# One wide comparison against a tensor in place of four narrow ones against a pointer, and bf16 products ahead of fp32 ones, in a graph network kernel

## The chip, the cores and the metric

The program runs on one core of one Trainium2 chip. The metric is the time of one execution on the device in microseconds (us). The core's engines are named as the profile names them: PE (TensorE), PEld (its weight loads), DVE (VectorE), ACT (ScalarE), POOL (GpSimd) and SP (SyncE, which only issues DMAs here).

## The reference, cut to what matters

There are 6,250 nodes with 128 features and E = 206,250 edges, sorted by `dst`.

```python
h = relu(layernorm(x))
theta = h[dst] - h[src]                              # L0, the gated layer
w = sigmoid(relu(theta @ W1 + b1) @ W2 + b2)
x = x + segment_sum(w * theta, dst) + indeg * (h @ W4 + b4)
h = relu(layernorm(x))
def gcn(h, W, b):                                    # L1, used twice
    s, d, w = edges plus one self-loop per node of weight 1
    dinv = rsqrt(segment_sum(w, d))
    return segment_sum((h @ W)[s] * (dinv[s] * w * dinv[d])[:, None], d) + b
h = relu(layernorm(gcn(h, W1, b1)) * gamma1 + beta1)
out = x + layernorm(gcn(h, W2, b2)) * gamma2 + beta2
```

## The kernel before

All engines run instruction streams written out by hand, and semaphores order them. `P` is 128.

**Prologue.** Layer norm of the nodes, the products `h @ W1` and `h @ W4`, and a table in HBM with a row `(P - b1, h)` per node. The product is also stored as three bf16 parts, `pwin_d`, whose sum is the fp32 value.

**The group loop** takes the edges in NG = 202 groups of 1,024, each in two halves (h = 0, 1) of KU = 4 chunks of 128 edges.
POOL gathers the 256-float source rows of a chunk with one indirect DMA (line 842), eight per group, into a ring of four half-group buffers `rows[u]`; before it reuses one it waits for `rows_used`.
PE forms `theta @ W1 + b1` in `apart(g, h)` (lines 1195 to 1209): for each chunk three bf16 products of a one-hot matrix `ohT` with the window `pwin` (line 1206, `h @ W1` of the destinations) and one fp32 product of the gathered rows with minus the identity (line 1208), all into `psE[h]`, one PSUM bank.
DVE applies relu and W2 with an accumulated sum per edge (`gate_sums`, line 1644), and ACT takes the sigmoid (L993), scales the rows by it (L998) and raises `rows_used`.
PE sums the scaled rows over the destinations with one-hot matrices that DVE makes (L1634, L1221).
SP loads the next groups' indices and windows in `load_group` (it waits for `rows_ready` and for `psE_ready[1]` of the group, which `apart(g, 1)` raises), and every fourth group it then loads finished sums (`sums_of`, line 619). DVE waits for these in `node_step(t, 0)` (line 1710), placed between its two halves of that group.

**The building steps.** The two later convolutions use a dense matrix instead of gathers for 38 of the 49 node tiles: tile t has a matrix S of 128 sources by 49 x 128 destinations, built from the edges of each source node.
`build_dve(at)` is the DVE part of one step, and there are 38 x 16 = 608 steps of PPS = 4 selector pairs. Each pair has a 128-wide comparison of `iota_row` with a pointer operand (line 1767) and a 98-wide comparison and multiplication with two pointer operands (line 1768).
`build_pe(at)` multiplies each pair (L1269), and `build_act` copies the result out (L1067). Tile by tile, S goes to HBM.
Steps 0 to 339 lie in the group loop from group 32 on, one behind each half group; steps 340 to 359 (TAIL = 20) follow the loop; in both, two selector buffers alternate. Steps 360 to 607 (TA = 248) use a ring of four in the `rows` buffers and are interleaved with the first convolution's dense products (`aggregate`, L1297), with the gathered tiles (POOL L862, DVE L1803, PE L1313), and with the layer norm chain of each finished tile (`conv_step`), at slots that a table gives (`STEP_OF`).
The chain's last DVE step, L1850, reads a product that PE issues in the slot before.

**Then** come the rest of the first convolution and the second, dense products with S read back from HBM.

`window_of(d)` on POOL (line 815) gathers the raw edges of tiles 2d and 2d + 1 from which `run_step` and `field_step` on DVE make the fields `f`. Its calls are spread over the group loop and the first convolution's batches.

Of the kernel before, what the change touches and what calls it, by code (L numbers as in the profile page):

```python
# [28 lines left out]
ALU = mybir.AluOpType  # L29
# [4 lines left out]
F = 128  # L34
E = 206250
P = 128
# [13 lines left out]
KU = K // U  # L50
# [23 lines left out]
HALF = P // 2  # L74
# [3 lines left out]
DTB = BUILT // 2  # L78
PPS = 4
STEPS = HALF // PPS  # L80
# [8 lines left out]
for slot in SLOTS[2 * G0:]:  # L89
    done = sum(map(len, STEP_AT.values()))  # L90
# [3 lines left out]
S1 = S0 + TAIL  # L94
# [89 lines left out]
def build_program(nc, x, src, dst, ew, c, out):  # L184
# [16 lines left out]
    with ctx:  # L201
        def sb(name, shape, dt=F32):
            return ctx.enter_context(nc.sbuf_tensor(name, shape, dt))

        def pb(name, shape, dt=F32):
            return ctx.enter_context(nc.psum_tensor(name, shape, dt))
# [38 lines left out]
        iota_row = sb("iota_row", [P, P])  # L245
# [3 lines left out]
        neg = sb("neg", [P, P])  # L249
# [37 lines left out]
        pwin = [sb(f"pwin{b}", [P, 3 * F], BF16) for b in range(2)]  # L287
        rows = [sb(f"rows{u}", [P, KU, 2 * F]) for u in range(2 * U)]
# [4 lines left out]
        diff = sb("diff", [P, KU, F])  # L293
# [45 lines left out]
        win = [flat(eqm)[:, b * 3 * P:(b + 1) * 3 * P] for b in range(2)]  # L339
        fld = [tst[b][:, 0:3, :] for b in range(2)]  # L340
        sel1 = sb("sel1", [P, PPS * (P + KEYS)])
        early_a = [diff, sel1[:, 0:PPS * P].rearrange("p (q a) -> p q a", q=PPS)]
        early_k = [flat(gated)[:, 0:PPS * KEYS].rearrange("p (q k) -> p q k", q=PPS),
                   sel1[:, PPS * P:].rearrange("p (q k) -> p q k", q=PPS)]
        late_a = [rows[r][:, :, 0:P] for r in range(RING)]
# [2 lines left out]
        def selectors(at):  # L348

            return (early_a[at % RING0], early_k[at % RING0]) if at < S1 else (late_a[at % RING], late_k[at % RING])  # L350
# [14 lines left out]
        psE = [pb(f"psE{h}", [P, KU, P]) for h in range(U)]  # L365
# [107 lines left out]
        def by_group(t):  # L473
            return t.rearrange("r (g e) -> r g e", g=GPP)
# [314 lines left out]
        def _(pool):  # L789
# [8 lines left out]
            s = nodes[0]  # L798
# [16 lines left out]
            def window_of(d):  # L815

                pool.wait_ge(win_stored_d, 48 * min(2 * (2 * d + LAG) + 1, NIT))
                pool.wait_ge(win_row_made, d + 1)
                if d > 1:
                    pool.wait_ge(turned_fields, d - 1)  # L820
                pool.indirect_dma_start(
                    out=win[d % 2].bitcast(I32), out_offset=None, in_=win_d,
                    in_offset=bass.IndirectOffsetOnAxis(ap=win_row[:, d:d + 1], axis=0)).then_inc(win_ready[d % 2], 16)

            with pool.If(windowed):
                s = passes[0]
                pool.wait_ge(tables_ready[0], 1)
                pool.iota(pair2, pattern=[[-2, P]], base=0, channel_multiplier=1, **small_ok).then_inc(iotas2, 1)
                pool.iota(node2[:, :], pattern=[[2 * P, DT]], base=0, channel_multiplier=2, **small_ok).then_inc(iotas2, 1)
                asked = 0  # L830
                for g in range(NG):
                    if g == G0 - 4 or (asked and asked < DTB and g > 3 and STEP_AT.get((g - 4, 1), range(0)).stop > 2 * STEPS * (asked - 1) + 4):
                        window_of(asked)
                        asked += 1
                    b = g % 2
                    pool.wait_ge(s["idx_ready"][b], 16 * (g // 2 + 1))
                    for h in range(U):
                        u = U * b + h
                        if g > 1:
                            pool.wait_ge(s["rows_used"][u], g // 2)  # L840
                        for j in range(KU):
                            pool.indirect_dma_start(  # L842
                                out=rows[u][:, j, :], out_offset=None, in_=tables[0],
                                in_offset=bass.IndirectOffsetOnAxis(ap=idx[b][:, h * KU + j:h * KU + j + 1], axis=0),
                            ).then_inc(s["rows_ready"][u], 16)
                for b in range(2):
                    pool.wait_ge(s["acc_done"][b], FIRST_USE)
                for n in (1, 2):
                    pool.wait_ge(tables_ready[n], 16 * NODE_TILES)
                    for i in range(NBATCH):  # L850
                        at = (n - 1) * NBATCH + i
                        u, tile_no = at % 4, at // BATCHES
                        if n == 1 and asked < DTB and BATCH1[i] >= 2 * STEPS * (asked - 1) + 12 - S1:
                            window_of(asked)
                            asked += 1
                        if at % BATCHES == 0:
                            pool.wait_ge(s["idx_ready"][tile_no % 2], 16 * FIRST_USE + 48 * (tile_no // 2 + 1))
                        if at > 3:
                            pool.wait_ge(s["rows_used"][u], FIRST_USE + at // 4)
                        for j in range(KU):  # L860
                            c = at % BATCHES * KU + j
                            pool.indirect_dma_start(  # L862
                                out=g_slot[u][:, j, :], out_offset=None, in_=tables[n],
                                in_offset=bass.IndirectOffsetOnAxis(ap=e_src[tile_no % 2][:, c:c + 1], axis=0),
                            ).then_inc(s["rows_ready"][u], 16)
            with pool.Else():
                for n in range(3):
                    s = passes[n]
# [274 lines left out]
        def _(pe):  # L1143
# [3 lines left out]
            s = nodes[0]  # L1147
# [47 lines left out]
            def apart(g, h):  # L1195

                s, b = passes[0], g % 2
                u = U * b + h
                pe.wait_ge(s["ohT_ready"][b], g // 2 + 1)
                pe.wait_ge(s["pwin_ready"][b], 16 * (g // 2 + 1))  # L1200
                if g:
                    pe.wait_ge(s["gate_done"][h], g)
                pe.wait_ge(s["rows_ready"][u], 16 * KU * (g // 2 + 1))
                for j in range(KU):
                    for part in range(3):
                        pe.matmul(psE[h][:, j, :], ohT[b][:, h * KU + j, :],  # L1206
                                  pwin[b][:, part * F:(part + 1) * F], start=(part == 0), stop=False)
                    done = pe.matmul(psE[h][:, j, :], neg[:, :], rows[u][:, j, 0:F], start=False, stop=True)  # L1208
                done.then_inc(s["psE_ready"][h], 1)

            def sum_unit(g, h):
# [146 lines left out]
            with pe.If(windowed):  # L1358
                for h in range(U):
                    apart(0, h)  # L1360
                for g in range(NG):
                    for h in range(U):
# [11 lines left out]
                        t = g // 4 - LAG  # L1374
# [14 lines left out]
            with pe.Else():  # L1389
                for n in range(3):  # L1390
                    s = passes[n]
# [12 lines left out]
        def _(dve):  # L1404
# [9 lines left out]
            s = nodes[0]  # L1414
# [82 lines left out]
            for q in range(GPP):  # L1497
                dve.tensor_scalar(by_group(relp_all)[:, q, :], by_group(dst_i)[:, q, :], basef[:, q:q + 1], None,
                                  ALU.subtract)
                done = dve.tensor_scalar(by_group(relr_all)[:, q, :].rearrange("r (j p) -> r p j", j=K),  # L1500
                                         by_group(dst_i)[:, q, :].rearrange("r (p j) -> r p j", j=K),
                                         basef[:, q:q + 1], None, ALU.subtract)
# [251 lines left out]
            def build_dve(at):  # L1754

                t, st = at // STEPS, at % STEPS
                if st == 0 and t % 2 == 0:
                    dve.wait_ge(fld_made, t // 2 + 1)
                f = fld[(t // 2) % 2]
                sel_a, sel_k = selectors(at)  # L1760
                if RING0 <= at < S1:
                    dve.wait_ge(sel_used, at - RING0 + 1)
                if at >= S1 + RING:
                    dve.wait_ge(sel_used, at - RING + 1)
                for q in range(PPS):
                    e = (t % 2) * HALF + st * PPS + q
                    dve.tensor_scalar(sel_a[:, q, :], iota_row[:, :], f[:, 0, e:e + 1], None, ALU.is_equal)  # L1767
                    done = dve.tensor_scalar(sel_k[:, q, :], iota_row[:, 0:KEYS], f[:, 1, e:e + 1], f[:, 2, e:e + 1],  # L1768
                                             ALU.is_equal, ALU.mult)
                done.then_inc(sel_made, 1)  # L1770
                if t % 2 == 0 and t // 2 + 1 < DTB and st < 4:
                    run_step(t // 2 + 1, st)
                if t % 2 and (t + 1) // 2 < DTB and st < 6:
                    field_step((t + 1) // 2, st)
# [32 lines left out]
            def conv_step(n, t, step):  # L1807

                c = conv[n]
                table = G if n == 1 else G2  # L1810
                _, pooled, i, at = DONE[n][t]
                if step == 1 and t:
                    dve.wait_ge(c["chain"], 5 * t)
# [64 lines left out]
            with dve.If(windowed):  # L1878
# [4 lines left out]
                for g in range(NG):  # L1883
                    t = g // 4 - LAG
# [37 lines left out]
            with dve.Else():  # L1922
# [6 lines left out]
                for n in range(3):  # L1929
                    s = passes[n]  # L1930
# [82 lines left out]
```

## Time and profile before

| | |
|---|---|
| median of 3 runs | 3714.09 us (3708.1 to 3719.81) |
| the profiled execution: its time | 3698.03 us |
| its span (the rows below) | 3696.0 us |
| mean granted TensorE clock | 0.932 |
| PE busy | 3047.1 us, 82% |
| PEld busy | 2940.3 us, 80% |
| DVE busy | 2574.7 us, 70% |
| POOL busy | 2361.1 us, 64% |
| ACT busy | 1199.5 us, 32% |

No engine is busy throughout, since the stages differ. The shares must be read per stage, and in each stage by what the idle time of the others ends on. An instruction's duration isn't its cost on DVE or PE, as the next one starts before it has ended; the distance from start to start is.

### The profile page before, as it was taken

The numbers are of one execution on the slowest core, as the hardware profiler recorded it, in microseconds if no ns is written. First come the engines' busy times: TensorE is split into PE (matmuls) and PEld (weight loads), VectorE is DVE, ScalarE is ACT, GpSimd is POOL, SyncE is SP. The second block draws the span as 40 slices with busy tenths as digits, with TensorE's granted clock in tenths as the row PEclk, the third lists the DMA queues.
The fourth block names the chain that finished last, engine by engine and source line by source line (L and its number), as shares of the span: only waits on it lengthen the run. The fifth ranks groups of instructions, "written<-read, shape, count | busy, mean of one in ns | idle before, by whom it ended". The sixth has DMA issues, their size and how long they took to land.

```text
span 3696.0 us, 80299 instructions
## 1 busy us (share of the span) xinstructions
PE 3047.1 (82%) x26341; PEld 2940.3 (80%) x26341; DVE 2574.7 (70%) x13043; ACT 1199.5 (32%) x3417; POOL 2361.1 (64%) x2461
## 2 busy tenths in 40 slices
PE   3566787887788878878778887988888999999998
PEld 3466677777777777777777777888888999999998
DVE  4444578888788878878788888999998333344443
ACT  3233444454445544445444543222222000000000
POOL 1577777777777777777777772444443453577775
PEclk7788899999989999999989996999999999999999
DMA  5556666777767766777667673333333777777786
GB/s 151 158 159 163 161 161 194 200 202 204 202 190 197 194 191 192 199 201 203 192 201 197 197 193 124 115 140 109 140 106 138 287 296 287 265 297 288 289 301 219
DMA packets 416392, 730.53 MB, mean 198 GB/s; under 512 B 157969, under 2 KB 295521, under 8 KB 407895
## 3 DMA queue, kind: packets, MB, share of 16 engines
q1 hardware_dynamic: 280604, 443.33, 35.3%
q0 software_dynamic: 104128, 267.61, 26.5%
q10 hardware_dynamic: 31248, 14.48, 1.4%
q8 instruction: 212, 3.47, 0.4%
q14 instruction: 200, 1.64, 0.1%
HBM read 566.75 MB, written 178.24 MB: 202 GB/s over the span
## 4 chain that ended last, share of the span: by engine, by line
POOL 27%; PE 22%; DVE 21%; issue 12%; DMA 11%; ACT 4%; SPq 2%; ACTq 0%; POOLq 0%; DVEq 0%
POOL rows L842 21%; PE psA L1297 11%; POOL V L862 6%; DVE rows L1768 5%; DMA rows<-table,idx 4%; DVE rows L1767 4%; DMA A<-sums 4%; DVE psE L1644 3%; PE psE L1208 2%; PE psE L1313 2%; ACT V L998 2%; DMA V<-table,relr 2%; PE psO L1269 2%; PE psE L1206 2%; DVE oh L1634 1%
## 5 line engine op out<-in xcount | busy, mean ns | idle before, releaser
L842 POOL DMA_INDIRECT rows<-table,idx x1616 | 1559.5, 965 | 513.9 <-issue 474.5
L862 POOL DMA_INDIRECT V<-table,relr x792 | 758.8, 958 | 546.7 <-PE psE L1313 272.6
L1208 PE MATMUL psE<-rows,neg 128*128 128x128 f32 x3232 | 764.3, 320 | 0.0
L1206 PE MATMUL psE<-pwin,ohT 128*128 128x128 bf16 x4848 | 568.9, 229 | 223.5 <-DMA rows<-table,idx 207.6
L1206 PEld LDWEIGHTS psE<-pwin,ohT 128*128 128x128 bf16 x4848 | 425.3, 104 | 274.4 <-issue 231.7
L1221 PE MATMUL psA<-V,oh 128*128 128x131 f32 x3232 | 481.0, 295 | 79.8 <-ACT V L998 72.9
L1208 PEld LDWEIGHTS psE<-rows,neg 128*128 128x128 f32 x3232 | 532.4, 207 | 0.0
L998 ACT ACTIVATE V<-rows,V 128x128 f32<-128x128 f32 x1616 | 516.9, 390 | 13.1
L1221 PEld LDWEIGHTS psA<-V,oh 128*128 128x128 f32 x3232 | 435.9, 207 | 90.1 <-issue 56.0
L1644 DVE SCALAR_TENSOR_TENSOR psE<-psE,v_w 128x128 f32<-128x128 f32 x1616 | 420.3, 320 | 117.5 <-PE psE L1208 116.0
L993 ACT ACTIVATE V<-z,b2col 128x4 f32<-128x4 f32 x404 | 121.7, 301 | 1004.5 <-DVE psE L1644 994.6
L1634 DVE TENSOR_SCALAR oh<-iota_row,relp 128x128 f32<-128x128 f32 x1616 | 342.1, 295 | 0.0
L1768 DVE TENSOR_SCALAR rows<-iota_row,tst 128x98 f32<-128x98 f32 x992 | 333.5, 337 | 0.0
L1767 DVE TENSOR_SCALAR rows<-iota_row,tst 128x128 f32<-128x128 f32 x992 | 283.3, 286 | 0.0
L1768 DVE TENSOR_SCALAR sel<-iota_row,tst 128x98 f32<-128x98 f32 x720 | 247.8, 345 | 0.0
L1768 DVE TENSOR_SCALAR gated<-iota_row,tst 128x98 f32<-128x98 f32 x720 | 246.5, 343 | 0.0
L1297 PE MATMUL psA<-G,A 128*128 128x128 f32 x1862 | 239.5, 279 | 4.7 <-DMA A<-s_d 4.7
L1297 PE MATMUL psA<-G,H 128*128 128x128 f32 x1862 | 238.1, 279 | 0.0
L1043 ACT ACTIVATE sdev<-var 128x1 f32<-128x1 f32 x98 | 19.7, 201 | 666.1 <-DVE var L1834 655.6
L1297 PEld LDWEIGHTS psA<-G,A 128*128 128x128 f32 x1862 | 223.7, 194 | 4.9 <-DMA A<-s_d 4.9
L1297 PEld LDWEIGHTS psA<-G,H 128*128 128x128 f32 x1862 | 223.2, 194 | 0.0
L1644 DVE DVE_READ_ACCUMULATOR psE<-psE,v_w 128x1 f32 x1616 | 222.6, 138 | 0.1
(190 smaller groups left out, 5033.3 us busy)
## 6 DMA issues: line engine op xcount, KB each, us to landing
A<-s_d SPq DMA_DIRECT2D x30, 3136.0 KB
H<-s_d SPq DMA_DIRECT2D x30, 3136.0 KB
relr<-relr_d SPq DMA_DIRECT2D x202, 256.0 KB
s_d<-A SPq DMA_DIRECT2D x57, 768.0 KB
s_d<-H SPq DMA_DIRECT2D x57, 768.0 KB
rows<-table,idx POOLq DMA_INDIRECT x1616
pwin<-pwin_d SPq DMA_DIRECT2D x202, 96.0 KB
s_d<-A SPq DMA_DIRECT2D x19, 832.0 KB
```

The source lines that it names most:

```text
L842: pool.indirect_dma_start(out=rows[u][:, j, :], out_offset=None, in_=tables[0], in_offset=bass.IndirectOffsetOnAxis(ap=idx[b][:, h * KU + ...
L862: pool.indirect_dma_start(out=g_slot[u][:, j, :], out_offset=None, in_=tables[n], in_offset=bass.IndirectOffsetOnAxis(ap=e_src[tile_no % 2 ...
L993: act.activation(V[b][:, h * KU:(h + 1) * KU, C_W:C_W + 1], z[h][:, :].unsqueeze(2), ACT.Sigmoid, bias=b2col[:, 0:1]).then_inc(s["sig"], 1)
L998: done = act.activation(V[b][:, jj, 0:F], rows[u][:, j, F:2 * F], ACT.Copy, scale=V[b][:, jj, C_W:C_W + 1])
L1206: pe.matmul(psE[h][:, j, :], ohT[b][:, h * KU + j, :], pwin[b][:, part * F:(part + 1) * F], start=(part == 0), stop=False)
L1208: done = pe.matmul(psE[h][:, j, :], neg[:, :], rows[u][:, j, 0:F], start=False, stop=True)
L1221: pe.matmul(psA[b][:, 0:AW], oh[b][:, jj, :], V[b][:, jj, 0:AW], start=(jj == 0), stop=False)
L1297: done = pe.matmul(psA[bank][:, 0:F], staged[:, k, :], table[:, k, :], start=(at == 0), stop=(at == NK - 1))
L1634: done = dve.tensor_scalar(oh[b][:, j, :], iota_row[:, :], relp[b][:, j:j + 1], None, ALU.is_equal)
L1644: done = dve.scalar_tensor_tensor(psE[h][:, j, :], psE[h][:, j, :], 0.0, vec["w2"][:, :], ALU.max, ALU.mult, accum_out=z[h][:, j:j + 1])
L1767: dve.tensor_scalar(sel_a[:, q, :], iota_row[:, :], f[:, 0, e:e + 1], None, ALU.is_equal)
L1768: done = dve.tensor_scalar(sel_k[:, q, :], iota_row[:, 0:KEYS], f[:, 1, e:e + 1], f[:, 2, e:e + 1], ALU.is_equal, ALU.mult)
```

## The change

In `build_dve`, the four pointer comparisons of a step (line 1767) become one `tensor_tensor` of 4 x 128 columns. Both of its inputs are broadcast: `iota_row` is repeated four times, and each of four adjacent field columns is repeated 128 times. The four two-pointer instructions then follow one another. The output buffers are the same; `diff` is only written as an access pattern.

In `apart`, the twelve bf16 products of a half group are issued first, behind the waits for `ohT`, `pwin` and the gate. The wait for the gathered rows comes after them, and the four fp32 products follow it. Only the first product of the bank carries the start flag, and only the last the stop flag.

On POOL, between the group loop and the convolutions, a loop may ask for further windows.

```diff
-        early_a = [diff, sel1[...]...]
+        early_a = [diff[:, :, :], sel1[...]...]
...
+                while asked < DTB and STEPS * (2 * asked - 1) < S1 + STEPS // 2:
+                    window_of(asked)
+                    asked += 1
...
-                pe.wait_ge(s["rows_ready"][u], 16 * KU * (g // 2 + 1))
                 for j in range(KU):
                     for part in range(3):
                         pe.matmul(psE[h][:, j, :], ohT[b][:, h * KU + j, :],
-                                  pwin[b][:, part * F:(part + 1) * F], start=(part == 0), stop=False)
-                    done = pe.matmul(psE[h][:, j, :], neg[:, :], rows[u][:, j, 0:F], start=False, stop=True)
+                                  pwin[b][:, part * F:(part + 1) * F], start=(j == 0 and part == 0), stop=False)
+                pe.wait_ge(s["rows_ready"][u], 16 * KU * (g // 2 + 1))
+                for j in range(KU):
+                    done = pe.matmul(psE[h][:, j, :], neg[:, :], rows[u][:, j, 0:F], start=False, stop=(j == KU - 1))
                 done.then_inc(s["psE_ready"][h], 1)
...
+                first = (t % 2) * HALF + st * PPS
+                dve.tensor_tensor(sel_a, iota_row[:, :].unsqueeze(1).broadcast_to([P, PPS, P]),
+                                  f[:, 0, first:first + PPS].unsqueeze(2).broadcast_to([P, PPS, P]), ALU.is_equal)
                 for q in range(PPS):
-                    e = (t % 2) * HALF + st * PPS + q
-                    dve.tensor_scalar(sel_a[:, q, :], iota_row[:, :], f[:, 0, e:e + 1], None, ALU.is_equal)
+                    e = first + q
                     done = dve.tensor_scalar(sel_k[:, q, :], iota_row[:, 0:KEYS], f[:, 1, e:e + 1], f[:, 2, e:e + 1],
                                              ALU.is_equal, ALU.mult)
```

## Rows read from the trace of the kernel before

**Rows 1.** Busy time by stage: stretch, length, five engines, clock, DMA share, GB/s.
```profile
core 0: us, PE busy (x) PEld busy (x) DVE busy (x) ACT busy (x) POOL busy (x), PEclk, DMA share, GB/s
...
480.00:2218.00 1738.00, 1396.45 (x12609) 1338.38 (x12605) 1408.99 (x7848) 845.13 (x2434) 1305.15 (x1349) 0.93 0.70 196
2218.00:2284.00 66.00, 49.80 (x276) 46.10 (x273) 49.80 (x250) 21.06 (x55) 0.95 (x1) 0.64 0.31 115
2284.00:2853.00 569.00, 501.15 (x4069) 477.80 (x4070) 552.61 (x2497) 135.18 (x316) 267.20 (x275) 0.97 0.35 122
2853.00:3696.00 843.00, 810.20 (x7161) 806.66 (x7160) 331.75 (x1251) 32.70 (x136) 498.30 (x524) 0.99 0.76 281
```

**Rows 2.** Waits in 2284 to 2853: total us, times, longest.
```profile
PE psO L1269 <- DVE rows L1768: 38.7, 50, 2.3
...
PE psN L1269 <- DVE rows L1768: 27.9, 36, 1.5
DVE Q L1850 <- PE psT L1259: 13.3, 18, 1.5
```

**Rows 3.** Groups of POOL in 480 to 2218 and in 200 to 400: busy, mean ns, idle before.
```profile
L842 POOL DMA_INDIRECT rows<-table,idx x1338 | 1294.7, 968 | 429.3 <-issue 393.0 <-ACT V L998 36.4
```
```profile
L842 POOL DMA_INDIRECT rows<-table,idx x160 | 152.5, 953 | 48.7 <-issue 46.6 <-ACT V L998 2.1
```

**Rows 4.** Waits in 480 to 2218.
```profile
DVE degs L1710 <- DMA A<-sums: 218.3, 41, 10.1
...
POOL rows L842 <- ACT V L998: 36.4, 54, 4.7
```

**Rows 5.** Timeline of DVE near 2507 us: start, duration, instructions.
```profile
2507.23 0.27 DVE L1767 TENSOR_SCALAR rows<-iota_row,tst 128x128 f32<-128x128 f32 x1
2507.43 0.31 DVE L1768 TENSOR_SCALAR rows<-iota_row,tst 128x98 f32<-128x98 f32 x1
2507.67 1.10 DVE L1803 TENSOR_SCALAR ohT<-iota_row,relr 128x128 f32<-128x128 f32 x4
2508.70 0.27 DVE L1767 TENSOR_SCALAR rows<-iota_row,tst 128x128 f32<-128x128 f32 x1
```

**Rows 6.** Timeline of DVE in the prologue.
```profile
25.94 0.69 DVE L1442 TENSOR_TENSOR tst<-psO,v_b 128x512 f32<-128x512 f32 x1 [6.16 <-PE psO L1160]
26.55 0.68 DVE L1445 CAST oh<-psO 128x512 bf16<-128x512 f32 x1
...
97.10 2.49 DVE L1500 TENSOR_SCALAR A<-G,basef 102x1024 bf16<-102x1024 int32 x1
99.19 0.91 DVE L1442 TENSOR_TENSOR tst<-psO,v_b 128x512 f32<-128x512 f32 x1
```

**Rows 7.** Timeline of PE near 1006 us.
```profile
1006.79 0.33 PE L1206 MATMUL psE<-pwin,ohT 128*128 128x128 bf16 x3 [1.39 <-DMA rows<-table,idx]
1006.95 0.44 PE L1208 MATMUL psE<-rows,neg 128*128 128x128 f32 x2
...
1008.56 1.03 PE L1269 MATMUL psO<-sel 128*128 128x98 f32 x8
1009.43 1.09 PE L1221 MATMUL psA<-V,oh 128*128 128x131 f32 x8
1010.36 0.33 PE L1206 MATMUL psE<-pwin,ohT 128*128 128x128 bf16 x3
```

**Rows 8.** The chain that ended last, near 1006 us: start, time, what.
```profile
1000.45 6.20 DMA rows<-table,idx
...
1008.45 0.29 PE psE L1208 x2
...
1010.40 4.95 DMA A<-sums
```

**Rows 9.** Timeline of POOL near 1018 and 1035 us.
```profile
1018.77 1.22 POOL L842 DMA_INDIRECT rows<-table,idx  x1 [1.05 <-ACT V L998]
...
1035.49 1.24 POOL L842 DMA_INDIRECT rows<-table,idx  x1 [0.30 <-issue]
```

More of the change, by code:

```diff
@@ L341, in build_program @@
         sel1 = sb("sel1", [P, PPS * (P + KEYS)])
-        early_a = [diff, sel1[:, 0:PPS * P].rearrange("p (q a) -> p q a", q=PPS)]
+        early_a = [diff[:, :, :], sel1[:, 0:PPS * P].rearrange("p (q a) -> p q a", q=PPS)]
         early_k = [flat(gated)[:, 0:PPS * KEYS].rearrange("p (q k) -> p q k", q=PPS),
```

## The prediction

> **What bounds the kernel now.** I read busy time by stage first, because an average over the span mixes stages with different limits [rows 1]. From 480 to 2218 us, the group loop with building steps, no engine is full: PE 1396 and DVE 1409 of 1738 us. From 2284 to 2853, the rest of the building, DVE is busy 552.6 of 569 us and PE 501. From 2853 on PE is busy 810 of 843 us; no step is built there and neither edit touches it. So the change can act in the loop, in the 66 us behind it, and in the 569 us.
>
> What ends the waits came second. In the 569 us PE waits for DVE's selectors, 38.7 + 27.9 = 66.6 us, which is nearly all of PE's 68 us of idle time; DVE waits for PE 13.3 us, of its 16 us of idle time [rows 1, 2]. DVE is the bound there, with PE 12% behind it.
>
> In the loop POOL is only 75% busy by the page, yet it is the bound: its idle time before a gather is 393.0 us of "issue" over 1284 times, a fixed 0.30 us between two gathers, and only 36.4 us in 54 waits for `rows_used` [rows 3, 4]. A gather with its gap takes 0.968 + 0.30 = 1.27 us, and 1338 of them and 11 window gathers are 1710 of the 1738 us. The rest is those 54 waits: each holds the usual 0.30, so 36.4 - 54 x 0.30 = 20 us is real. Nothing done on DVE or PE can give the loop more than these 20 us, unless it changes the gather itself.
>
> The chain of waits and the timelines show where the 20 us come from. One group in four DVE stands still for the finished sums, 218.3 us in 41 waits [rows 4]. The rows land at 1006.65 (1000.45 + 6.20), PE needs until 1008.7 for `apart`, SP then issues its loads, and the sums' DMA leaves at 1010.40 and takes 4.95 us [rows 8]. DVE's gate comes after that, ACT follows, and POOL gets its buffer at 1018.77 after a gap of 1.05 us, 0.75 more than usual [rows 9].
>
> **Step 1, the comparison on DVE.** The cost is the distance of the starts. L1767 starts at 2507.23 and L1768 at 2507.43: 0.20 us for 128 columns with a pointer. L1768 costs 0.24 [rows 5]. The four comparisons removed are 4 x 0.20 = 0.80 us a step. No 512-column fp32 instruction with two SBUF inputs stands in the trace; the nearest is L1442, 512 fp32 columns of a `tensor_tensor` from PSUM and SBUF, one input broadcast, with the next instruction 26.55 - 25.94 = 0.61 us behind it [rows 6]. Not shown is a step of zero along the innermost columns. The bound from above is the slowest row with an awkward access, L1500: 99.19 - 97.10 = 2.09 us for 1024 columns, so 1.05 us for 512. The bound from below is 512 columns with no fixed part: 0.61 us for 512 and 0.20 for 128 give 0.41 / 384 = 1.07 ns a column, so 0.55 us. I take 0.61, as a repeated element needs no more addresses than L1442's input. Gain: 0.80 - 0.61 = 0.19 us a step at most, 0.18 with a little loss from small overlaps; the ends are 0.25 and -0.25. The four L1768 then follow one another; L1803, also with two pointers, runs four in 2508.70 - 2507.67 = 1.03 us, 0.26 each at 128 columns, so 98 columns are no dearer than the 0.24 they cost now [rows 5].
>
> The Trainium skill would say otherwise: "VectorE: DVE Perf Modes" (section on the perf-mode tier table) lets an fp32 `tensor_scalar` in SBUF run at two columns a cycle and `tensor_tensor` at one, and its table of costs (section on the TRN2 errata) gives 58 cycles plus the columns over that rate at 0.96 GHz. That is an estimate of 4 x 127 = 508 ns before and 594 ns after, a loss of 0.09 us a step. The row has 0.20 and not 0.127 us for the narrow instruction, and nearly the page's figure for the wide one, so the trace decides against the loss.
>
> What a step's 0.18 us is worth depends on the stage:
> - 2284 to 2853: 248 steps x 0.18 = 44.6 us of DVE time, where DVE is the bound. PE could follow down to its 501 us, 68 us less than now [rows 1], so it doesn't catch it. But each finished tile ties DVE to a product that PE issued one slot before (18 waits, 13.3 us now [rows 2]), and a PE with less slack is late there more often. I deduct 5: **40 us**.
> - 2218 to 2284: 20 steps x 0.18 = 3.6 us; PE has 0.64 of its clock here [rows 1] and shares the path: **3 us**.
> - The loop: 340 steps x 0.18 = 61 us of DVE time, under POOL's gathers: nothing by itself. Were POOL not the bound, all of it would show.
>
> **Step 2, bf16 products ahead.** A half group's `apart` takes 1008.56 - 1006.79 = 1.77 us behind the landing of the rows, 0.44 a chunk, of which three bf16 products are 0.16 [rows 7]. Afterwards only the four fp32 products (eight records) stand behind the landing: eight such records run from 1009.43 to 1010.36, 0.93 us [rows 7]. So `psE_ready` comes 0.84 us sooner wherever the rows are last. That PE also saves 1.77 - (12 x 0.055 + 0.93) = 0.18 us a half group, by fewer changes between bf16 and fp32, is hidden, since PE is only 80% busy in the loop. The 0.84 us carries through SP's loads and the sums' DMA to the gate and POOL. Of the 54 waits with 20 us in all, many are shorter than 0.84 and vanish, and a few are longer (the longest is 4.7 [rows 4]) and only shrink: I take **14 us**, between 0 (another transfer ends last) and 20.
>
> No wait is added. Behind the moved one only PE's own stream is queued, as before, and no DMA is moved. SP's `load_group` waits for the same semaphores.
>
> **Step 3, the extra windows.** The loop over the groups asks for window 0 at group 28, window 1 at 38 and then one every 16 groups, window 11 at 198 (its condition worked out from the constants), so `asked` is 12 behind it. The new loop's condition is 16 x (2 x 12 - 1) = 368 < 360 + 8, false. It issues nothing: 0. `diff[:, :, :]` is a way of writing: 0.
>
> **Sum.** 40 + 3 + 14 = 57 us. The profiled execution took 3698.0 us around its span of 3696.0, so it would be 3641. The median of the runs is 16 us above it, 3714.1, so I predict 3657 us there. All times below are on the median's scale. What a measurement of this kernel can tell from no change is about 0.3%, 11 us; the three runs differ by 12.
>
> **Rivals.**
> - *PE and DVE share the loss* (0.16). In the 569 us both end near full, and the ties between them eat half of the gain, 20 instead of 40. For it: 18 waits and PE at 88%. Against: the ring of four steps. 3677.
> - *The loop gives more* (0.06). All 20 us of waits go, and the gathers, 968 ns here against 953 ns before the building begins [rows 3], lose their stretch of 15 ns x 1338 = 20 us, as fewer DVE instructions meet them: 26 us more than forecast, 3631.
> - *The wide comparison costs about what the four did* (0.06), 0.75 to 0.85 us: only the loop's 14 us are left, less or more a few, 3700 to 3714.
> - *It costs more* (0.04), through the repeated element, up to L1500's rate: 0.25 us x 268 = 67 us lost, less 14: 3767. It decides from 0.85 us on.
> - *The wide comparison holds up POOL* (0.08), the one by which the loop itself ends slower. POOL is the bound, so whatever a DVE instruction adds to a gather is added to the time. Some gathers take 1.24 instead of 0.95 us [rows 9]. If each of the 340 wide comparisons in the loop stretched a gather by these 0.29 us, that were 99 us, less the 57: 3756. It turns the sign from 57 / 340 = 0.17 us each. Against it: today's steps also keep DVE reading for as long, and the stretch is 15 ns on average. The Trainium skill, "SBUF — State Buffer" (section on the two separate sides), has such a mechanism, a port pair that DVE and GpSimd lock for a whole instruction, two-input operations among the holders. No run here shows yet whether one long hold is worse than four short ones.
>
> The forecast has 0.60. That gives faster 0.60 + 0.16 + 0.06 = 0.82, within 0.3% 0.06, slower 0.12. The forecast's own range is 3640 to 3672, and with the rivals, the unknown price (0.25 to -0.25 us a step) and the waits, 3622 to 3712 should hold the time 8 times in 10.
>
> **What would show it.** Step 1: a `tensor_tensor` of 512 columns with about 0.69 us of duration and 0.61 us to the next start, 608 times, L1768 unchanged; the stretch from the first `rows` selector to the last near 529 us instead of 569, PE over 92% busy in it. Step 2: bf16 products in twelves and fp32 in eights; POOL's waits for `rows_used` near 20 us with their usual gaps, the 41 waits of DVE at L1710 not longer, the last gather of the loop near 2204 instead of 2218. Step 3: 11 windows in the loop from group 38 on, as before. The rest, 843 us, unchanged. Wrong makes it a gather mean above 968 ns, a wide comparison over 0.7 us from start to start, or waits of DVE for PE that grow.

## The result, and the profile after

The change made the kernel a little faster: 3689.9 us (3684.9 to 3697.0, 11 runs) against 3709.8 us (3701.8 to 3719.8, 11 runs) before. The ratio is 0.9947, its 95% interval 0.9935 to 0.996. Forecast were 3657 us and a gain of 57; measured is a gain of 20.

The profiled execution of the changed kernel took 3692.8 us, with a span of 3690.8, only 5 us under that of before. That execution of before happened to lie 12 us under its median and this one lies 3 above its own, so the stages below add up to 5 us and the medians differ by 20. The missing 15 belong to no stage that one execution shows.

Busy time by stage, after (columns as in [rows 1]):

```profile
core 0: us, PE busy (x) PEld busy (x) DVE busy (x) ACT busy (x) POOL busy (x), PEclk, DMA share, GB/s
...
480.00:2253.00 1773.00, 1375.49 (x12624) 1325.99 (x12622) 1341.14 (x6848) 846.92 (x2438) 1355.95 (x1351) 0.91 0.68 192
2253.00:2316.00 63.00, 46.09 (x260) 42.24 (x260) 44.86 (x178) 19.73 (x49) 0.85 (x1) 0.71 0.32 115
2316.00:2846.00 530.00, 490.79 (x4067) 475.12 (x4067) 502.09 (x1750) 135.19 (x316) 307.62 (x275) 0.97 0.38 131
2846.00:3691.00 845.00, 813.83 (x7161) 810.98 (x7161) 332.83 (x1253) 32.69 (x136) 498.49 (x524) 0.98 0.76 281
```

Beside [rows 1] the reader sees two large differences of opposite sign. The stretch of the ring steps fell from 569 to 530 us, as forecast. The loop, 1738 us in [rows 1], is now 1773 us long: its last gather starts at 2252.9 us, before at 2218.1, so 35 us later. The 66 us behind it are 63, and the rest is 845 for 843.

The wide comparison, in the view of its line (duration min, median, max; first and last start):

```profile
L1770 DVE TENSOR_TENSOR rows<-iota_row,tst x248: 649/680/750, 2315.7 to 2844.6; 128x512 f32<-128x512 f32 x124
L1770 DVE TENSOR_TENSOR diff<-iota_row,tst x180: 670/686/750, 468.1 to 2312.3; 128x512 f32<-128x512 f32 x180
L1770 DVE TENSOR_TENSOR sel<-iota_row,tst x180: 659/683/718, 474.0 to 2314.2; 128x512 f32<-128x512 f32 x180
```

The gathers of the loop, in the page's groups:

```profile
L842 POOL DMA_INDIRECT rows<-table,idx x1616 | 1610.2, 996 | 497.9 <-issue 471.3
```

The page of before has 965 ns for the same group. That is 31 ns x 1616 = 50 us more on the engine that bounds the loop. The waits in the loop, after:

```profile
DVE degs L1714 <- DMA A<-sums: 278.1, 41, 11.1
...
PE psE L1212 <- DMA rows<-table,idx: 205.4, 130, 4.9
...
POOL rows L842 <- ACT V L1001: 24.5, 63, 2.3
```

POOL's real waits for buffers are 24.5 - 63 x 0.30 = 6 us, where [rows 4] gave 20. So the loop's balance is 50 us of longer gathers less 14 us of waits, 36, against 35 measured.

Where the 50 us come from is seen on one place of the two timelines, DVE first, then POOL:

```profile
2024.76 0.31 DVE L1648 SCALAR_TENSOR_TENSOR psE<-psE,v_w 128x128 f32<-128x128 f32 x1
...
2029.78 0.68 DVE L1770 TENSOR_TENSOR sel<-iota_row,tst 128x512 f32<-128x512 f32 x1
2030.39 1.04 DVE L1774 TENSOR_SCALAR sel<-iota_row,tst 128x98 f32<-128x98 f32 x4
```

```profile
2024.90 0.95 POOL L842 DMA_INDIRECT rows<-table,idx  x1 [0.30 <-issue]
...
2028.65 0.95 POOL L842 DMA_INDIRECT rows<-table,idx  x1 [0.30 <-ACT V L1001]
2029.90 1.39 POOL L842 DMA_INDIRECT rows<-table,idx  x1 [0.30 <-issue]
2031.59 1.06 POOL L842 DMA_INDIRECT rows<-table,idx  x1 [0.30 <-issue]
```

The gather at 2029.90 starts 0.12 us into a wide comparison and takes 1.39 us in place of 0.95. The one at 2024.90 starts inside an instruction that reads PSUM and one SBUF tensor and takes its usual 0.95. Over all gathers of the trace that follow their predecessor without a wait, those that start 0.05 to 0.10 us into a wide comparison take 1.44 us on average, 0.20 to 0.25 us in 1.27, 0.40 to 0.45 us in 1.08, and from 0.55 us on 0.95: each is held until about 0.56 us behind the comparison's start, just short of the next instruction's. The 453 that start while DVE does nothing take 0.946 us, as do those inside L1648. All told, 168 gathers start inside one of the loop's 340 wide comparisons, and beyond 0.945 us they take 49 us, which is nearly the whole difference. It also works the other way: the five that start in the first 0.03 us of a comparison take 0.94 us, and there DVE is late instead, with 0.65 to 0.67 us to its next start in place of 0.60.

The same was to be seen before the change. The gather of 1.24 us at 1035.49 in [rows 9] starts inside the longest DVE instruction of the loop, on DVE's timeline of before:

```profile
1035.44 0.47 DVE L1623 TENSOR_SCALAR ohT<-relr,iota_col 128x1024 bf16<-128x1024 bf16 x1
```

### The profile page after: what moved, and what is told of

It reads as the page before. It is cut to its first block, busy times and chain, and to the rows that moved or that the text cites. A ratio compares the mean times of both kernels' runs of the same rounds, so it can differ in the third digit from the quotient of the medians.

```text
span 3690.8 us, 78073 instructions
## 1 busy us (share of the span) xinstructions
PE 3006.1 (81%) x26341; PEld 2919.7 (79%) x26341; DVE 2452.5 (66%) x11219; ACT 1200.0 (33%) x3417; POOL 2452.6 (66%) x2461
## 4 chain that ended last, share of the span: by engine, by line
POOL 28%; PE 22%; DVE 17%; issue 13%; DMA 11%; ACT 6%; SPq 3%; ACTq 0%; POOLq 0%; DVEq 0%
POOL rows L842 18%; PE psA L1301 10%; POOL V L865 10%; DMA rows<-table,idx 5%; DVE psE L1648 4%; DVE rows L1774 4%; DMA A<-sums 3%; ACT V L1001 2%; PE psO L1273 2%; PE psN L1273 2%; PE psE L1212 2%; PE psE L1317 2%; DVE rows L1770 2%; DVE oh L1638 2%; PE psA L1225 1%
## 5 line engine op out<-in xcount | busy, mean ns | idle before, releaser
L842 POOL DMA_INDIRECT rows<-table,idx x1616 | 1610.2, 996 | 497.9 <-issue 471.3
L865 POOL DMA_INDIRECT V<-table,relr x792 | 799.4, 1009 | 480.1 <-issue 220.8
L1212 PE MATMUL psE<-rows,neg 128*128 128x128 f32 x3232 | 492.8, 299 | 297.1 <-DMA rows<-table,idx 296.7
L1212 PEld LDWEIGHTS psE<-rows,neg 128*128 128x128 f32 x3232 | 423.9, 205 | 328.9 <-DMA rows<-table,idx 328.2
L1648 DVE SCALAR_TENSOR_TENSOR psE<-psE,v_w 128x128 f32<-128x128 f32 x1616 | 419.6, 320 | 103.3 <-PE psE L1212 101.5
L1208 PE MATMUL psE<-pwin,ohT 128*128 128x128 bf16 x4848 | 363.7, 229 | 15.7 <-DMA pwin<-pwin_d 15.7
L1208 PEld LDWEIGHTS psE<-pwin,ohT 128*128 128x128 bf16 x4848 | 332.0, 104 | 24.9 <-issue 15.9
L1774 DVE TENSOR_SCALAR rows<-iota_row,tst 128x98 f32<-128x98 f32 x992 | 263.1, 349 | 0.0
L1648 DVE DVE_READ_ACCUMULATOR psE<-psE,v_w 128x1 f32 x1616 | 225.0, 139 | 0.1
L1273 PE MATMUL psN<-gated,diff 128*128 128x98 f32 x1440 | 213.5, 298 | 9.5 <-DVE gated L1774 9.5
L1301 PE MATMUL psA<-Q,A 128*128 128x128 f32 x1862 | 219.9, 277 | 0.0
L1301 PE MATMUL psA<-Q,H 128*128 128x128 f32 x1862 | 219.2, 277 | 0.0
```

The costliest lines, as they stand in the source:

```text
L842: pool.indirect_dma_start(out=rows[u][:, j, :], out_offset=None, in_=tables[0], in_offset=bass.IndirectOffsetOnAxis(ap=idx[b][:, h * KU + ...
L865: pool.indirect_dma_start(out=g_slot[u][:, j, :], out_offset=None, in_=tables[n], in_offset=bass.IndirectOffsetOnAxis(ap=e_src[tile_no % 2 ...
L1208: pe.matmul(psE[h][:, j, :], ohT[b][:, h * KU + j, :], pwin[b][:, part * F:(part + 1) * F], start=(j == 0 and part == 0), stop=False)
L1273: done = pe.matmul(psS[at % 2][:, :, 2 * q:2 * q + 2], sel_a[:, q, :], sel_k[:, q, :].rearrange("p (k d) -> p k d", d=2), start=True, stop ...
L1301: done = pe.matmul(psA[bank][:, 0:F], staged[:, k, :], table[:, k, :], start=(at == 0), stop=(at == NK - 1))
L1648: done = dve.scalar_tensor_tensor(psE[h][:, j, :], psE[h][:, j, :], 0.0, vec["w2"][:, :], ALU.max, ALU.mult, accum_out=z[h][:, j:j + 1])
```

## The experiments

Times are medians beside the runs of the kernel before of the same chip job; the ratio is what compares kernels of different jobs. "Gather" is the mean of the 1616 gathers of the loop, "last" the start of the last of them, "ring" the stretch from the first two-pointer instruction of the ring steps to the end of the last.

| kernel | us | ratio to before (95%) | gather ns | last us | ring us |
|---|---|---|---|---|---|
| before | 3709.8 | | 965 | 2218.1 | 569 |
| the change | 3689.9 | 0.9947 (0.9935 to 0.996) | 996 | 2252.9 | 530 |
| e1_wide_late | 3659.1 | 0.987 (0.9852 to 0.9889) | 966 | 2217.4 | 527 |
| e2_apart_only | 3701.3 | 0.998 (0.9964 to 0.9996) | 965 | 2216.3 | 569 |
| e3_wide_only | 3700.7 | 0.9978 (0.9966 to 0.999) | 995 | 2265.0 | 527 |
| e4_two_halves | 3671.8 | 0.9898 (0.9882 to 0.9914) | 971 | 2218.6 | 540 |
| e5_four_wide | 3696.4 | 0.9962 (0.9946 to 0.9978) | 967 | 2218.9 | 569 |
| e6_copy_512 | 3612.5 | one run | 972 | 2213.7 | 492 |
| e7_order_only | 3694.6 | 0.9978 (0.9963 to 0.9994) | 963 | 2208.7 | 569 |
| e8_sums_early | 3633.4 | 0.9784 (0.9763 to 0.9804) | 964 | 2195.2 | 530 |
| e9_sums_early_old_products | 3634.6 | 0.9788 (0.9769 to 0.9807) | 964 | 2195.4 | 527 |
| e10_wide_sums_early | 3672.6 | 0.9923 (0.9906 to 0.9941) | 986 | 2229.1 | 530 |
| e11_split_rows_onehot | 3626.7 | 0.9788 (0.9775 to 0.9801) | 960 | 2185.5 | 527 |

**e1_wide_late: the wide comparison only behind the loop.**

```diff
+                wide = at >= S0
+                if wide:
                     dve.tensor_tensor(sel_a, ...)                    # 512 columns
                 for q in range(PPS):
+                    if not wide:
+                        dve.tensor_scalar(sel_a[:, q, :], iota_row[:, :], f[:, 0, e:e + 1], None, ALU.is_equal)
```

> The wide comparison is used only in the steps behind the group loop (step 340 on); the 340 steps of the loop have four narrow ones; bf16 products ahead. Theory hold (a gather that starts inside a wide comparison is held until its end, and POOL bounds the loop): gather mean in the loop back from 996 to about 965 ns, last gather of the loop at about 2205 us instead of 2253, the later building stretch as short as with the change (about 530 us), time about 3655 (3648 to 3664). Rival (the loop is longer because of the moved bf16 products): last gather stays near 2250, time about 3690.

Measured 3659.1 us, gather 966 ns, ring 527 us, as the hold has it. The page's row of the gathers:

```profile
L842 POOL DMA_INDIRECT rows<-table,idx x1616 | 1560.9, 966 | 512.3 <-issue 476.6
```

The last gather started at 2217.4, not at 2205: the holds are gone, but 33 us of waits for buffers are back, 17 without their usual gaps. So the wide comparison in the loop costs 3689.9 - 3659.1 = 31 us of the time, and by this trace step 2 doesn't give the 14 us.

**e2_apart_only: only the bf16 products ahead.** Line 1767 as before, `apart` as after.

> Only the bf16 products ahead; all comparisons narrow. Theory hold: gather mean 965 ns, last gather at 2204 to 2212, later stretch 569 us as before, time 3696 to 3704 (before: 3710). Rival (the moved products lengthen the loop): last gather near 2250, time near 3745.

3701.3 us, in the slower half of what was expected; the last gather, at 2216.3, missed its 2204 to 2212 and came only 2 us sooner than before. The moved products do no harm. By the ratio they gain 7 us, with an interval from 1.5 to 13; the two traces show less, since the traced execution of before is 12 us under its median and this one only 2. Why they gain little, shows the chain that ended last near 1005 us of this kernel (start, time, what):

```profile
999.52 5.42 DMA rows<-table,idx
...
1005.05 0.33 SPq L510
...
1005.42 0.43 SPq L579
...
1005.90 0.43 SPq L580
...
1006.38 0.43 SPq L581
...
1006.87 0.30 SPq L501
...
1008.56 5.98 DMA A<-sums
```

Before the change, PE stood in this chain between the landing and SP [rows 8]. Now PE is out of it, and SP's own four loads, which wait for the same landing, fill nearly the same time. They did so before the change as well, where the last of them ended 0.26 us ahead of PE's 1008.74:

```profile
1008.05 0.43 SPq L581 DMA_DIRECT2D eww<-in_edge_weight  x1
```

The sums leave 1008.56 - 1004.94 = 3.6 us behind the landing, before 1010.40 - 1006.65 = 3.75 [rows 8]. From SP's first load behind the landing to the load of the sums it is 3.70 us before and 3.54 here, the medians of 44 groups. Of 0.84 us, 0.1 to 0.2 came through.

**e3_wide_only: only the wide comparison,** products in the order of before.

> Only the wide comparison, everywhere; products in the order of before. Theory hold: gather mean 996 ns, last gather at 2253 to 2268 as the waits for buffers come back (up to 14 us), later stretch 530 us, time 3690 to 3708. Rival: last gather near 2210, time near 3660.

3700.7 us, gather 995 ns, last gather at 2265.0, all inside the expectation. The whole change is 11 us faster than this (12 us at the last gather), so beside wide comparisons the products ahead give nearly what I forecast. Beside narrow ones (e2) they give 2 us by the trace and 8 by the medians. With intervals of some 6 us to either side, 8 and 11 are not shown to differ, and the two parts of the change may simply add.

**e4_two_halves: two comparisons of 256 columns.**

```diff
-                dve.tensor_tensor(sel_a, ...512 columns...)
+                for q in range(0, PPS, 2):
+                    dve.tensor_tensor(sel_a[:, q:q + 2, :], ...256 columns...)
```

> Two comparisons of 256 columns per step in place of one of 512, everywhere; bf16 products ahead. Theory hold: what one comparison adds to the gathers is its length squared over twice the gather's period of 1.25 us, 2 x 0.33 x 0.33 / 2.5 = 0.087 us a step in place of 0.60 x 0.60 / 2.5 = 0.144, so 340 x 0.057 = 19 us back in the loop, gather mean near 984 ns, last gather near 2235; DVE pays 0.06 us more a step, 248 x 0.06 = 15 us in the later stretch; time about 3686 (3678 to 3694). Rival linear (each microsecond with two SBUF inputs costs POOL the same): gather mean at or above 996, time about 3705.

3671.8 us, better than both. The ring stretch pays about 10 us (540), and the gathers of the loop come down to 971 ns, less than the square of the length gives:

```profile
L842 POOL DMA_INDIRECT rows<-table,idx x1616 | 1569.9, 971 | 504.7 <-issue 470.7
```

The linear rival is out for the loop. The square underrates the gain, and the trace shows two reasons. The number of gathers that start inside a comparison is the same, 167 for 168, but each is held 0.10 us on average and not half of 0.33: the hold ends about 0.04 us before the next instruction starts, and gathers that start in the first 0.03 us aren't held. That is 17 us in place of 49. And fewer gathers happen to start inside the 1024-column one-hot (L1627), 68 in place of 110, which saves another 5.

**e5_four_wide: four two-tensor comparisons of 128 columns.** As e4, with pieces of one.

> Four comparisons of 128 columns per step, each with two tensor inputs instead of a pointer; bf16 products ahead. Theory hold by length: 0.20 us each, like the pointer form, so gather mean 965 to 971 ns, last gather at 2216 to 2220, later stretch like before (about 565 us), time about 3700. Rival (two-input instructions hold POOL up whatever their length): gather mean 985 ns or more, last gather at 2240 or later, time 3725 or more.

Gather 967 ns, last at 2218.9, 3696.4 us: as with pointers. A 128-column comparison costs DVE the same either way (ring 569 us). In the loop a gather that starts inside one of the four is held only to that one's end, so there the two inputs cost POOL next to nothing.

In the ring stretch, which the expectation didn't look at, it is otherwise. DVE, POOL, and the group of the gathers there (L865, before L862) in this kernel:

```profile
2503.08 0.89 DVE L1771 TENSOR_TENSOR rows<-iota_row,tst 128x128 f32<-128x128 f32 x4
```

```profile
2503.26 1.53 POOL L865 DMA_INDIRECT V<-table,relr  x1 [0.30 <-issue]
```

```profile
L865 POOL DMA_INDIRECT V<-table,relr x268 | 324.4, 1210 | 168.8 <-PE psE L1317 96.9 <-issue 71.9
```

The gather starts inside the first of the four and is held until the row of four ends. The mean of the 268 gathers is 1210 ns here, 1126 with two halves (e4), 1123 with the change and 972 before; a row of four pointer comparisons (e7) leaves it at 967. So in that stretch two inputs do matter, and short pieces in a row hold POOL no less than one wide instruction. It costs nothing there: the stretch is 569 us as before, and POOL waits 97 us in it for PE. Why the same row holds a gather so much longer in the ring than in the loop stays open: the gathers and the selector buffers are both other ones, and no run separates them.

**e6_copy_512: a 512-column copy with one input in the place of the comparison.**

```diff
-                dve.tensor_tensor(sel_a, iota_row..., f..., ALU.is_equal)
+                dve.tensor_copy(sel_a, iota_row[:, :].unsqueeze(1).broadcast_to([P, PPS, P]))
```

> In place of the wide comparison a copy of 512 fp32 columns with one input (the comparison is left out, so the selectors and the result are not the reference's). Theory hold by length, whatever the inputs: gathers that start inside the copy are held until near its end; if it takes 0.35 us the gather mean is near 970 to 980 ns, if 0.6 us near 996. Rival (only two-input instructions hold): gather mean at or under 965 ns, and gathers that start inside the copy take 0.95 us.

The copy needs 0.34 us from start to start. DVE, then POOL, in this kernel:

```profile
1001.35 0.42 DVE L1770 COPY sel<-iota_row 128x512 f32<-128x512 f32 x1
1001.69 1.04 DVE L1773 TENSOR_SCALAR sel<-iota_row,tst 128x98 f32<-128x98 f32 x4
```

```profile
1001.40 1.19 POOL L842 DMA_INDIRECT rows<-table,idx  x1 [0.31 <-issue]
1002.90 1.05 POOL L842 DMA_INDIRECT rows<-table,idx  x1 [0.30 <-issue]
```

The gather at 1001.40 is held although the copy has one input. So the hold needs no second input; in the loop, among instructions that read SBUF alone, what counts is how long one lasts. The ring stretch fell to 492 us with PE busy 472 and DVE 441: from about there PE would be the bound, close to the floor of 501 that I took from [rows 1].

**e7_order_only: narrow comparisons first, the two-pointer instructions behind them.**

> Four narrow pointer comparisons, and behind them the four two-pointer instructions, which follow one another as with the change; bf16 products ahead. Theory hold: the long instruction does it, not the order: gather mean 964 to 968 ns, last gather at 2215 to 2220, time 3696 to 3704, as e2_apart_only. Rival (four two-pointer instructions in a row hold POOL up): gather mean 980 ns or more, last gather at 2235 or later.

Gather 963 ns, 3694.6 us, ratio equal to e2's. The last gather came at 2208.7, 6 us sooner than the earliest expected, in a job in which the kernel before was 5 us faster as well. The row of two-pointer instructions isn't the cause.

**e8_sums_early: the sums loaded before the next groups' loads,** on top of e1.

```diff
+                    if g % 4 == 0 and LAG <= g // 4 < QUADS:
+                        sums_of(g // 4 - LAG)
                     if g + 2 < NG:
                         load_group(g + 2)
...
-                    if g % 4 == 0 and LAG <= g // 4 < QUADS:
-                        sums_of(g // 4 - LAG)
```

> The kernel of e1_wide_late, and SP loads the finished sums of a group before its loads of the group after next, not behind them. Theory chain (the bf16 products ahead gave the loop only 2 us in e1 and e2 because SP's own loads run beside PE and end just as late, and DVE waits for the sums' DMA behind them): the 225 us that DVE waits at its first step on the sums fall under 40, POOL's waits for buffers from 33 us to their usual gaps (under 20), last gather near 2203, time 3640 to 3650 against 3659. Rival (the waits for buffers come from late landings of rows or PE's slower clock): POOL's waits stay at 30 us or more, time 3655 to 3660.

3633.4 us, better than expected: 26 us less than e1 by the medians, 32 by the ratios. The waits in the loop:

```profile
POOL rows L842 <- issue: 393.1, 1290, 0.3
...
POOL rows L842 <- ACT V L1001: 15.2, 50, 0.3
...
DVE degs L1714 <- DMA A<-sums: 6.1, 8, 1.5
```

Fifty waits of 15.2 us are exactly the usual gaps of 0.30: POOL is never held up by a buffer any more. DVE's 225 us of standing still are 6. The loop now is POOL's gathers end to end, 22 us shorter than e1's.

**e9_sums_early_old_products: e8 with the products in the old order.**

> The kernel of e8_sums_early with the bf16 and fp32 products in the order of before. Theory chain: POOL bounds the loop and nothing of 0.84 us per half group is on its path once DVE doesn't stand still: within 3 us of e8. Rival (the products ahead shorten the way from landing to the freed buffer and matter by themselves): slower than e8 by 8 us or more.

3634.6 against 3633.4 us, within the noise, and the last gathers at 2195.4 and 2195.2. With the stall gone, step 2 is worth nothing that these runs can tell.

**e10_wide_sums_early: the changed kernel with the sums early.**

> The changed kernel (wide comparison everywhere) with the sums loaded early as in e8_sums_early. Theory: without DVE standing still POOL alone sets the loop, and the wide comparison costs its stretch of the gathers, 31 ns x 1616 = 50 us, undiluted: gather mean near 996 ns, last gather near 2245 (e8: 2195), time near 3683 (e8: 3633). Rival (the stretch came with the stalls, as DVE's work bunches up behind them): gather mean under 985 ns, time under 3665.

3672.6 us and gathers of 986 ns, both between the two expectations:

```profile
L842 POOL DMA_INDIRECT rows<-table,idx x1616 | 1593.5, 986 | 492.2 <-issue 479.4
```

The time lies 46 us above e11, which ran in the same job and differs by the split besides, and by its ratio 0.0139 x 3710 = 52 us above e8. The traces put its last gather 34 us behind e8's and 44 behind e11's. The hold is therefore not a result of the stalls, and its size depends on how DVE's and POOL's steps happen to lie: 31 ns a gather in one loop, 22 in this one.

**e11_split_rows_onehot: the 1024-column one-hot of each group cut in two,** on top of e8.

```diff
-                dve.tensor_scalar(ohT[b][:, :, :], ...1024 columns...)
+                for j in (0, KU):
+                    dve.tensor_scalar(ohT[b][:, j:j + KU, :], ...512 columns...)
```

> The kernel of e8_sums_early with DVE's 1024-column one-hot instruction of each group (0.40 us from start to start, one input) cut into two of 512 columns. Theory hold: gathers that start inside it took 1.11 to 1.24 us; halves hold for a good half as long: gather mean 2 to 5 ns lower than e8's 964, time 3 to 8 us less than e8. Rival: no change of the gather mean, time within 2 us.

The gather mean is 960 ns, 4 under e8's, as expected, and the last gather 10 us sooner. But the ratios are equal, 0.9788 and 0.9784, and the 6.7 us between the medians are matched by 6.5 us between the runs of before in the two jobs. Whether the split gains anything stays open. At 3626.7 us it is the fastest full version measured, and e8, with 78 us under the runs of before of its job, is as good.

## Why the prediction was wrong

**What bounds each stage** was right. POOL set the loop's time: 50 us of longer gathers, less 14 us of waits, came out as 35 us of a later end, and when e8 took the waits away the loop followed. DVE set the ring stretch.

**Step 1, price of the wide comparison:** right. 0.61 us was forecast; the distance from L1770 to the next start is 2030.39 - 2029.78 = 0.61, the duration 0.68. The repeated element costs nothing extra, and the four two-pointer instructions cost 0.24 us each. The estimate by the Trainium skill (0.09 us a step lost) was wrong on the side of the narrow instruction, whose 0.20 us the rows showed. Its figure for the fp32 copy does hold here: "VectorE: DVE Perf Modes", section on the TRN2 errata, gives 58 cycles plus 512 columns at two a cycle, an estimate of 0.33 us, and e6 shows 0.34.

**Step 1, the ring stretch and the stage ahead of it:** right. 40 and 3 us were forecast; 569 became 530 and 66 became 63.

**Step 1, the loop:** this is the step that failed. "340 steps x 0.18 = 61 us of DVE time, under POOL's gathers: nothing by itself." The saving is hidden, but the instruction isn't. A gather that starts inside the wide comparison is held until about its end, and that lengthens the engine that bounds the loop by 50 us in the trace; 31 us of the time is what e1 gives back. I had this as a rival with a chance of 0.08, at up to 0.29 us a step and a turning point of 0.17. Measured is 50 / 340 = 0.15 us a step, just under that point, so the sign held and most of the gain went. The mechanism was named, the chance was too low, and the evidence lay in the trace: I quoted the gather of 1.24 us in [rows 9] without asking what DVE was doing at 1035.49. It was inside L1623, 0.47 us long. Of 52 gathers that start in the first 0.2 us of an L1623 before the change, all but two took 1.10 to 1.25 us. I argued instead that the steps of before keep DVE reading for as long. That is true and beside the point, as each piece was 0.20 us. The Trainium skill's rule ("SBUF — State Buffer", section on the two separate sides: the port pair is locked for a whole instruction, and the other side is blocked fully) agrees with the length of the holds in the loop, in e6 and for L1623 too. In e5's ring stretch the trace goes beyond it: a gather is held for up to 0.75 us behind a row of instructions of 0.20 each. Which port it is, no run here shows.

**Step 2:** that the work behind the landing shrinks is right: in e2 the eight fp32 records take 0.99 us, from 1005.03 to PE's next start at 1006.02, for 1.77 before and 0.93 forecast. The second step that failed is "The 0.84 us carries through SP's loads": SP's own loads stand behind the same landing, and the sums leave only 0.1 to 0.2 us sooner (e2). That the waits for buffers come from DVE's standing still for the sums was right (e8). Some of the 14 us came all the same: 11 us between e3 and the change, by the ratios 7 (e2), 8 (e7) and 14 (e5) beside narrow comparisons, each give or take 6, and none with the sums early. By what way, if not through the sums, isn't settled; I have no run that looks at it alone.

**Step 3:** right. The condition is false, and the trace has the same 12 windows in the loop, 11 of them from group 38 on, and 19 in all.

**Sum:** 57 forecast, 20 measured. The hold took 31 of the missing 37. The other 6 I can't place: the ratios' intervals are about 5 us wide to either side. The forecast's other terms, without the hold, gave 3657, and e1, which is the change without its hold in the loop, measured 3659. That closeness is in part luck. The 3657 starts from the 3714.1 us of three runs, where before measured 3709.6 beside e1, so the gain is 50 and not 57. It is made of a term too small and one too large: in e1's trace the ring stretch gained 42 us and not 40, and the loop 1 us and not 14, or about 10 if the 12 us by which the traced execution of before lies under its median fall into the loop.

## What to carry to other kernels

Where POOL's gathers set the time, don't price a DVE instruction by its total time alone: look at what the gathers that start inside the longest DVE instructions cost. Many short instructions may be the better choice there and one wide one elsewhere, in the same kernel (e1). But look at the gathers again afterwards: a row of short two-tensor comparisons cost the loop's gathers next to nothing and those of the ring stretch more than the wide one did (e5). And before a path is shortened, ask what else waits for the same event; moving a load ahead of its queue (e8) gave more than making the work in front of it faster.

## What the runs showed of the hardware that I had not expected

- A gather that starts up to about 0.5 us into a 0.68 us DVE instruction ends 0.1 to 0.5 us later; with one input (a copy of 0.42 us, a one-hot of 0.47 us) likewise; inside a 128-column instruction on PSUM and one SBUF tensor not at all (0.95 us). A gather that starts in the first 0.03 us isn't held, and the DVE instruction is late by about 0.05 us instead.
- Four 128-column comparisons of two tensors in a row hold a gather of the ring stretch to the end of the row, up to 0.75 us; four with a pointer don't (e5, e7).
- A 128-column fp32 comparison costs DVE 0.20 us from start to start with a pointer or with a second tensor (e5), while a 512-column copy costs 0.34 and a 512-column comparison of two tensors 0.61.
